# GpSimd's copy of the second weights signals a semaphore in place of a drain, in a two-layer attention and mixture-of-experts kernel

### What does this kernel compute?

```python
# x: (4, 1024, 256), ctx: (4, 64, 256)
x = x + L0_xattn(ctx, layernorm(x), ...)      # shifted rows and a strided convolution
x = x + L0_ffn(layernorm(x), ...)             # the part that the change touches
x = x + L1_xattn(layernorm(x), ctx, ctx, ...) # 16 heads
x = x + L1_ffn(layernorm(x), ...)             # 8 experts, top 2, gated

def L0_ffn(X, ...):
    shared = silu(X @ sW1 + sb1) @ sW2 + sb2
    activation = sqrt(softplus(X @ routing_W.T + expert_bias))
    top_vals, top_idx = top_k(activation, 2)          # two experts and two weights for each row
    combine = sum(one_hot(top_idx, 8) * top_vals[..., None], axis=-2)
    hdn = silu(einsum('nd,edh->enh', X, rW1) + rb1)   # h = 128
    y = einsum('enh,ehd->end', hdn, rW2) + rb2
    return shared + einsum('ne,end->nd', combine, y)
```

### What does the change do?

GpSimd's copy of the second weights now increments a semaphore, `l_w2`, and GpSimd waits for that semaphore where it had a drain. There are four such copies, two for each half. Besides, the two semaphores `b2_hi` and `b2_lo` of the bias become one, `b2_sb`, that is awaited for 2.

```diff
-                for (t, done), at_slot in zip(parts, paced[2:]):
+                for i, ((t, done), at_slot) in enumerate(zip(parts, paced[2:])):
                     po.wait_ge(s[done], 16 * half * (g + 1))
-                    po.tensor_copy(N0[:, t:t + half, D:D + 1], m2[:, t:t + half].rearrange("p (t a) -> p t a", a=1))
-                    po.drain()
+                    po.tensor_copy(N0[:, t:t + half, D:D + 1],
+                                   m2[:, t:t + half].rearrange("p (t a) -> p t a", a=1)).then_inc(s["l_w2"], 1)
+                    po.wait_ge(s["l_w2"], 2 * g + i + 1)
                     send(1, t, t + half, "l_sc2", at_slot)
...
-                    pe.wait_ge(s["b2_hi"], 1)
-                    pe.wait_ge(s["b2_lo"], 1)
+                    pe.wait_ge(s["b2_sb"], 2)
...
-            last.then_inc(s["b2_hi"], 1)
+            last.then_inc(s["b2_sb"], 1)
...
-                ve.wait_ge(s["b2_hi"], 1)
+                ve.wait_ge(s["b2_sb"], 1)
...
-                last.then_inc(s["b2_lo"], 1)
+                last.then_inc(s["b2_sb"], 1)
```

More of the change, by code:

```diff
@@ L278, in build @@
             pre_t pre_ts wqt_p wqt_sb k_p k_sb v_p v_sb a_p vw_p st_sb st_out00 st_out01 st_out02 st_out10 st_out11 st_out12 st_out20 st_out21 st_out22 st_out30 st_out31 st_out32
-            b2_in b2_hi b2_lo b2_zero sw_in rw_in
-            l_sa l_sb l_sc2 y_back y_late l_nr l_tp l_xa l_xd l_lg l_lt l_tn l_ev l_su l_hs l_sy l_xu
+            b2_in b2_sb b2_zero sw_in rw_in
+            l_sa l_sb l_sc2 l_w2 y_back y_late l_nr l_tp l_xa l_xd l_lg l_lt l_tn l_ev l_su l_hs l_sy l_xu
             f_tp f_xt f_h f_hs f_y f_ys
```

### What does the profiler show before the change?

How to read it: one execution, slowest core, us unless ns; L and a number is a source line. 1 busy time by engine, 2 the same in 40 slices (tenths; PEclk the granted TensorE clock), 3 DMA queues, 4 the chain that set the end, 5 groups by cost and what they waited for, 6 DMA issues and landing times.

```text
span 872.5 us, 16585 instructions
## 1 busy us (share of the span) xinstructions
PE 777.5 (89%) x4538; PEld 675.8 (77%) x4538; DVE 496.2 (57%) x1345; ACT 489.3 (56%) x1374; POOL 432.2 (50%) x398
## 2 busy tenths in 40 slices
PE   2889986988999679999999999699999999999991
PEld 1646535777688568999998999688999999999990
DVE  5837855543355557888888978766222222244332
ACT  1457644544466468888777788445444444444440
POOL 2200735543687259888754678724542444322221
PEclk9899998989999879999999999799999999999996
DMA  8899993775699695374350052542444433555524
GB/s 255 283 309 332 321 327 122 225 214 172 152 233 241 187 323 108 51 207 86 56 140 2 24 206 74 179 152 93 134 139 142 134 102 100 160 169 175 165 91 162
DMA packets 126531, 147.22 MB, mean 169 GB/s; under 512 B 10711, under 2 KB 118028, under 8 KB 125420
## 3 DMA queue, kind: packets, MB, share of 16 engines
q1 hardware_dynamic: 94936, 96.23, 36.8%
q0 software_dynamic: 19856, 38.88, 16.3%
q10 hardware_dynamic: 11654, 11.05, 3.9%
HBM read 73.37 MB, written 72.74 MB: 167 GB/s over the span
## 4 chain that ended last, share of the span: by engine, by line
PE 64%; POOL 9%; issue 8%; DVE 6%; ACT 5%; DMA 4%; DVEq 2%; SPq 2%; another core or an unknown queue 1%; POOLq 0%; ACTq 0%
PE psum L719 24%; PE psum L995 7%; PE psum L1017 6%; PE psum L1083 6%; PE psum L1088 6%; PE psum L1084 6%; POOL xs_dram L567 3%; POOL xs_dram L644 3%; PE psum L1097 3%; ACT pr L1365 2%; PE psum L898 2%; PE psum L1005 2%; PE psum L1065 2%; POOL pr L636 2%; DMA X<-in_x_dram 1%
## 5 line engine op out<-in xcount | busy, mean ns | idle before, releaser
L656 POOL DMA_INDIRECT yk_dram<-ys,L x55 | 54.9, 998 | 150.5 <-ACT ys L1439 150.3
L567 POOL DMA_INDIRECT xs_dram<-N,slots x64 | 66.1, 1033 | 105.9 <-DVEq L1725 49.3
L594 POOL DMA_INDIRECT X<-yl_dram,slots_y x64 | 101.6, 1588 | 33.2 <-issue 14.4
L1365 ACT ACTIVATE pr<-psum,nmx 128x64 f32<-128x64 f32 x512 | 108.4, 364 | 12.6 <-DVE nmx L2072 12.5
L1083 PE MATMUL psum<-whi,xTh 128*128 x284 | 109.5, 386 | 4.3 <-ACT xTh L1419 4.3
L2168 DVE TENSOR_TENSOR hs<-psum,hs 128x384 f32<-128x384 f32 x71 | 39.7, 559 | 125.7 <-PE psum L1088 89.7
L719 PE MATMUL psum<-w_sb,cz 128*128 x426 | 104.0, 380 | 1.4 <-ACT ys L1439 1.2
L1084 PE MATMUL psum<-wlo,xTh 128*128 x284 | 96.0, 338 | 0.0
L644 POOL DMA_INDIRECT xs_dram<-N,slots x64 | 68.2, 1065 | 39.4 <-ACT ys L1439 24.8
L719 PEld LDWEIGHTS psum<-w_sb,cz 128*128 128x128 f32 x426 | 75.4, 190 | 9.6 <-issue 2.3
L636 POOL TENSOR_TENSOR pr<-pr,sm 128x1024 f32<-128x1024 f32 x32 | 62.5, 1954 | 27.2 <-DVE sm L2079 24.5
(11 more groups left out here) (339 smaller groups left out, 1877.4 us busy)
## 6 DMA issues: line engine op xcount, KB each, us to landing
fx<-xs_dram SPq DMA_DIRECT2D x80, 130.0 KB
xs_dram<-fill SPq DMA_DIRECT2D x4, 2600.0 KB
yl_dram<-fy SPq DMA_DIRECT2D x80, 128.0 KB
xs<-xs_dram SPq DMA_DIRECT2D x71, 130.0 KB
wlo<-in_L_ffn_W_dram SPq DMA_DIRECT2D x4, 1536.0 KB, 10.0
ym<-yk_dram ACTq DMA_DIRECT2D x12, 512.0 KB
xs_dram<-cz SPq DMA_DIRECT2D x1, 5200.0 KB, 27.8
xs_dram<-cz SPq DMA_DIRECT2D x8, 650.0 KB
```

What stands on the lines that cost most here:

```text
L567: po.indirect_dma_start(XS, bass.IndirectOffsetOnAxis(ap=slot[k][:, t:t + 1], axis=0), N0[:, t, :], None).then_inc(s[done], 16)
L594: po.indirect_dma_start(X[:, t, :], None, YL[b // 2], bass.IndirectOffsetOnAxis(ap=slot_y[k][:, t:t + 1], axis=0), compute_op=ALU.add).the ...
L656: po.indirect_dma_start(YK, bass.IndirectOffsetOnAxis(ap=yid[:, j:j + 1], axis=0), ys[j % YB], None).then_inc(s[f"y_out{j % YB}"], 16)
L1365: last = act(pr[b][:, S * h:S * h + S], bank[2 * b + h // 8][:, S * (h % 8):S * (h % 8) + S], ACT.Exp, bias=nmx[:, h:h + 1])
```

### What were the times without the change?

| what | value |
|---|---|
| median of 3 runs | 879.34 us (879.42, 875.6, 879.34) |
| profiled execution | 874.3 us, its span 872.5 us |
| busy share of the span | PE 89%, PEld 77%, DVE 57%, ACT 56%, POOL 50% |
| chain that ended last | PE 64%, POOL 9%, issue 8%, DVE 6%, ACT 5%, DMA 4% |
| DMA in the slice from 109 to 131 us | 9 tenths busy, 327 GB/s |
| DMA in the slice from 131 to 153 us | 3 tenths busy, 122 GB/s |
| scatters of the first layer (L567) | 64, of 1033 ns each |

### What was predicted before the run?

The prediction took GpSimd's scatters to be the limit until 146 us in the first layer's routed part, with most of the gain there not collected. Sum: 879.34 - 2.8 - 1 = 875.5 us, range 871.5 to 879.5.

### Faster or slower?

Slower: a run takes 1.9% more time than it did.

The changed kernel takes 893.6 us (median of 10 runs, 891.21 to 900.04) against 878.89 us for the kernel before (872.47 to 882.73). The medians differ by 14.7 us. The ratio of the runs is 1.0191, with a 95% interval from 1.0158 to 1.0225, which would be 16.8 us of 878.89 us; either way the kernel became slower by far more than the noise. The profiled execution took 894.89 us, with a span of 893.1 us.

The account below looks back on a forecast made before the run.

Parts of the forecast that it names:

- The waits of 7.64 and 6.19 us: First layer's routed part: GpSimd's waits after the first and second copies of second weights, said to leave the path.
- the 0.5 us allowed: Allowance for a semaphore's round trip on GpSimd, put in place of each of the two waits in the first half.
- 12.8 us were forecast: First half's second scatters on GpSimd: claimed to end about 12.8 us earlier, from 7.64 + 6.19 - 1.0.
- The landing, forecast near 131 us: Landing of the first half's second scatters, claimed near 131 instead of 143.8 us.
- the first tile then waits for ScalarE's last eviction: TensorE's routed part: also waits for ScalarE's last eviction of the shared result, ending at 143.38 us, limiting the gain.
- The size of the gain: Whole kernel: 2.8 us from earlier first transposes plus perhaps 1 us from shorter TensorE rest and loads not meeting scatters.
- The second half's drains: Second half's two drains on GpSimd: claimed to end inside waits for the paced scatters and give nothing.
- The merged bias semaphore: The bias's single semaphore: claimed to have the same order and cost nothing.
- about 143.5 us: TensorE's first transposes of the routed part: claimed to move from 146.31 to about 143.5 us, a gain of 2.8 us.
- the scatters would fall into a stretch in which the DMA engines are busy: Rival: scatters delay routed weights on DMA engines 9 tenths busy; 3 us late means about 882 us; no own chance.
- the copy's signal would come no sooner than the drain had ended: Rival on GpSimd: signal and drain both stand behind scatters still being issued; time stays at 879 us; no own chance.

### Why was the prediction wrong?

The forecast was 875.5 us, 3.8 us faster; the change made the kernel slower, 893.6 against 878.9 us (ratio 1.0191, 1.0158 to 1.0225).

**The main cause.** The drains stood between runs of scatters, and each made a pause of 6 to 8 us. Without them GpSimd issues 32 scatters in one run, from 88.9 to 131.0 us. During that run TensorE's completion signals, the semaphore increments that tell ScalarE that a group of matmuls is done, came many microseconds late: in the shared expert's first layer the four signals came 1.6, 7, 15 and 14 us after the modelled ends of the matmuls. As each step there waits for the one before, its last SiLU moved from 112.70 to 134.51 us, ScalarE's last eviction from 142.30 to 164.76 us, and the first expert tile with it from 146.31 to 165.94 us. Two waits for the scatters' landing in place of the two drains brought the time back to 877.4 us (ratio to before 0.9985, 0.9959 to 1.0011), with all four SiLUs done by 112 us. With the 16 second scatters of the first half left out, and no drain, it took 875.1 us (0.9959, 0.9919 to 0.9998). So it is the unbroken run of scatters that costs, and not the missing drain by itself.

**What held and what did not, step by step.**
- The waits of 7.64 and 6.19 us were the drains', and they went: 0.28 us replaced each, less than the 0.5 us allowed. The last scatter of the first half began 11.5 us earlier, or 13.6 us counted from the first scatter, where 12.8 us were forecast. The landing, forecast near 131 us, came at 136.35 us, 5.4 us after the last scatter's end (1.3 us in the kernel before); it did not set the time, as the evictions came later still.
- That the first tile then waits for ScalarE's last eviction, with VectorE's weight copy close by, was right too: it starts at 165.94 us, 0.1 us after that eviction ends, and the first product with the copied weights at 168.21 us, after the copy of 167.35 us.
- The size of the gain may have been about right if the signals had not been held: the kernel without the 16 second scatters took 875.05 us, 3.4 us below its own reference of 878.44 us. It is a hint and no more, since that kernel also moves fewer rows.
- The second half's drains gave nothing, as said, or at most little: the kernel with the two landing waits lacks them and takes the time of before. The merged bias semaphore was not tried alone; that kernel has it too.

**The step that failed.** The forecast said that the first transposes move to "about 143.5 us", because ScalarE's eviction ends at 143.38 us and VectorE's copy at 144.04 us. It took these ends of the old trace as fixed, while the change moved 16 scatters of GpSimd under the very work that leads to them. In place of 143.38 us the eviction ended at 165.84 us, and in place of 144.04 us the copy ended at 167.82 us. A sign stood in the old timeline: the second SiLU of the shared expert waited until 109.94 us for matmuls that end at 106.6 us by the trace, among the last scatters before the drain, and in the pause the next signals were at most 0.2 us late.

**The rivals named.** That the scatters would fall into a stretch in which the DMA engines are busy, and cost time, was the right side for the wrong reason. It blamed the load of the DMA engines and late weights: with the 16 second scatters cut to a quarter of their bytes the kernel still took 892.7 us, and in the changed kernel the first tile waited for ScalarE, not for weights: the DMA engines had nothing left to move from 153 to 160 us (busy share 0.00). That the copy's signal would come no sooner than the drain had ended was refuted by the 0.28 us from the copy to the next scatter.

**What stays open.** By which path a run of scatters holds TensorE's signals was not tried: the writing of the descriptors by GpSimd and their handling behind it were not told apart. Why the first scatters of the first run hold nothing is open too, while in the kernel before even runs of four and eight scatters in the second half held signals for up to 2.3 us (153.75 to 158.52 us) and 5.3 us (179.69 to 190.33 us). The Trainium skill ("DMA: Bandwidth & Descriptors", SWDGE vs HWDGE vs iDMA) says that a core of GpSimd computes the descriptors of such transfers in software and appends them to rings; no run here shows whether that is where the signals meet them.

### What carries over to other kernels?

A drain or a wait may be worth more for the pause that it makes than it costs on its own engine: before taking one away, look at what the freed engine will issue into that time, and at who works beside it. Where an engine starts late and the profile names a remote core or an unknown queue in a program of one core, compare the recorded rise of the semaphore with the end of the instruction that raises it. Long runs of GpSimd scatters are worth breaking beside chains of dependent TensorE work; here, waiting for the earlier scatters' landing did it as well as a drain (877.4 us against 879.0 us).

### What did the runs show of the hardware that was not expected?

- TensorE's completion signals, 0.01 to 0.02 us after the modelled end when no scatter is issued, came up to 15 us late in a run of 32 scatters, and two signals of groups that take at least 1.7 us each came 0.1 us apart. In four kernels the held signals were let go 2.4 to 3.5 us after the end of the last scatter of the run; in the changed kernel that was before the last landing (134.49 against 136.35 us).
- The delay goes with the run of scatters and not with their bytes: 16 scatters of 64 words in place of 260 held the signals as long as whole rows (last signal at 134.63 against 134.49 us). The length of the run does not say it all. In the first 16 us after the first scatter no recorded signal of these kernels was more than 0.6 us late, but the second half's shorter runs held signals too: in the kernel before, four scatters for up to 2.3 us and eight for up to 5.3 us.
- GpSimd's drain waited for its scatters to land: in the kernel before, the two drains of the first half ended 0.7 and 0.4 us after the last landing.
- TensorE's clock fell while it waited. By the windows of 84 to 146 us (columns: length, busy us and instructions of PE, PEld, DVE, ACT and POOL, then the granted clock, DMA share and GB/s), the granted clock was 0.99 in the kernel before

```profile
84.00:146.00 62.00, 48.43 (x199) 29.31 (x197) 41.24 (x150) 34.17 (x58) 35.42 (x37) 0.99 0.84 270
```

and 0.83 in the kernel after, whose fourth group of matmuls in the shared expert's first layer, after an idle time of 5.1 us, ran mostly at the lower level, 1.2 GHz (granted clock 0.56 from 117.0 to 120.6 us; 1.06 us for a matmul that takes 0.59 us otherwise).

```profile
84.00:146.00 62.00, 40.26 (x140) 23.89 (x139) 30.12 (x112) 25.64 (x46) 32.67 (x34) 0.83 0.91 289
```
